# Another order of the stages in a software-pipelined expert loop, and deeper buffering in the combine after it

## The diff under test

In each turn of the block loop, TensorE's `down` moves from second to last place, VectorE copies `ht` before it gates the next block, and ScalarE takes silu before the weighted copy of `down`'s result. `xo` and `so` get a buffer for each of the eight groups and are loaded by the sync queue, one group of each behind every row load from the ninth on. The planes get four buffers in place of two. The room for this comes from closing the buffers of the earlier phases (`xt_hi`, `xt_lo`, `meta`, `slot_i`) ahead of the expert phase.

```diff
-        FG = 2
+        FG, RP = 2, 4
...
-        pl = sb("pl", [P, 2, TOPK, FG * DM])
-        xo, so = sb("xo", [P, 2, FG * DM]), sb("so", [P, 2, FG * DM])
+        pl = sb("pl", [P, RP, TOPK, FG * DM])
+        xo, so = sb("xo", [P, FGROUPS, FG * DM]), sb("so", [P, FGROUPS, FG * DM])
...
-            for q in range(2):
-                sp.dma_start(xo[:, q, :]..., tok(x_dram)[q]).then_inc(xs_in[q], 16)
-                sp.dma_start(so[:, q, :]..., tok(s_dram)[q]).then_inc(xs_in[q], 16)
+                q = g - EXPERTS // EG
+                if 0 <= q < FGROUPS:
+                    for dst, src in ((xo, x_dram), (so, s_dram)):
+                        sp.dma_start(dst[:, q, :]..., tok(src)[q]).then_inc(xs_in[q], 16)
...
             for q in range(FGROUPS):
-                wait(sp, silu_done, q - 1)
+                wait(sp, silu_done, q - RP + 1)
                 for k in range(TOPK):
-                    sp.dma_start(pl[:, q % 2, k, :]..., tok(y_d[k * T:(k + 1) * T, :])[q]).then_inc(planes_in[q % 2], 16)
+                    sp.dma_start(pl[:, q % RP, k, :]..., tok(y_d[k * T:(k + 1) * T, :])[q]).then_inc(planes_in[q % RP], 16)
...
-                for stage, lag in ((turn_rows, 0), (down, L_D), (hidden, L_H), (turn_hidden, L_U)):
+                for stage, lag in ((turn_rows, 0), (hidden, L_H), (turn_hidden, L_U), (down, L_D)):
...
-                for stage, lag in ((take_rows, 0), (take_down, L_D), (silu, L_H)):
+                for stage, lag in ((take_rows, 0), (silu, L_H), (take_down, L_D)):
...
-                if q + 2 < FGROUPS:
-                    act.dma_start(xo[:, q % 2, :]..., tok(x_dram)[q + 2]).then_inc(xs_in[q % 2], 16)
-                    act.dma_start(so[:, q % 2, :]..., tok(s_dram)[q + 2]).then_inc(xs_in[q % 2], 16)
...
-                for stage, lag in ((gated, L_H), (take_hidden, L_U)):
+                for stage, lag in ((take_hidden, L_U), (gated, L_H)):
```

More of the change, by code:

```diff
@@ L1916, in experts_phase @@
         w_in, rows_in = [sem(f"w_in{i}") for i in range(EXPERTS // EG)], [sem(f"rows_in{i}") for i in range(RX)]
-        sent, planes_in = [sem(f"sent{i}") for i in range(RY)], [sem(f"planes_in{i}") for i in range(2)]
-        xs_in, out_sent = [sem(f"xs_in{i}") for i in range(2)], [sem(f"out_sent{i}") for i in range(2)]
+        sent, planes_in = [sem(f"sent{i}") for i in range(RY)], [sem(f"planes_in{i}") for i in range(RP)]
+        xs_in, out_sent = [sem(f"xs_in{i}") for i in range(FGROUPS)], [sem(f"out_sent{i}") for i in range(2)]
         block = ctx.enter_context(nc.Block())
@@ L1944, in _ @@
                     weights(g)
-            for q in range(2):
-                sp.dma_start(xo[:, q, :].rearrange("p (t d) -> p t d", d=DM), tok(x_dram)[q]).then_inc(xs_in[q], 16)
-                sp.dma_start(so[:, q, :].rearrange("p (t d) -> p t d", d=DM), tok(s_dram)[q]).then_inc(xs_in[q], 16)
+                q = g - EXPERTS // EG
+                if 0 <= q < FGROUPS:
+                    for dst, src in ((xo, x_dram), (so, s_dram)):
+                        sp.dma_start(dst[:, q, :].rearrange("p (t d) -> p t d", d=DM), tok(src)[q]).then_inc(xs_in[q], 16)
             for r in range(RY):
@@ L1951, in _ @@
             for q in range(FGROUPS):
-                wait(sp, silu_done, q - 1)
+                wait(sp, silu_done, q - RP + 1)
                 for k in range(TOPK):
-                    sp.dma_start(pl[:, q % 2, k, :].rearrange("p (t d) -> p t d", d=DM),
-                                 tok(y_d[k * T:(k + 1) * T, :])[q]).then_inc(planes_in[q % 2], 16)
+                    sp.dma_start(pl[:, q % RP, k, :].rearrange("p (t d) -> p t d", d=DM),
+                                 tok(y_d[k * T:(k + 1) * T, :])[q]).then_inc(planes_in[q % RP], 16)
             for q in range(2):
@@ L2035, in _ @@
                 wait(act, out_sent[q % 2], 16 * (q // 2))
-                act.activation(res[:, q % 2, :], pl[:, q % 2, 0, :], ACT.Silu).then_inc(silu_done, 1)
+                act.activation(res[:, q % 2, :], pl[:, q % RP, 0, :], ACT.Silu).then_inc(silu_done, 1)
                 act.wait_ge(added, q + 1)
                 act.dma_start(tok(out)[q], res[:, q % 2, :].rearrange("p (t d) -> p t d", d=DM)).then_inc(out_sent[q % 2], 16)
-                if q + 2 < FGROUPS:
-                    act.dma_start(xo[:, q % 2, :].rearrange("p (t d) -> p t d", d=DM), tok(x_dram)[q + 2]).then_inc(xs_in[q % 2], 16)
-                    act.dma_start(so[:, q % 2, :].rearrange("p (t d) -> p t d", d=DM), tok(s_dram)[q + 2]).then_inc(xs_in[q % 2], 16)
         @block.vector
@@ L2081, in _ @@
             for q in range(FGROUPS):
-                dve.wait_ge(planes_in[q % 2], 64 * (q // 2 + 1))
-                dve.tensor_tensor(pl[:, q % 2, 0, :], pl[:, q % 2, 0, :], pl[:, q % 2, 1, :], ALU.add).then_inc(near_done, 1)
+                dve.wait_ge(planes_in[q % RP], 64 * (q // RP + 1))
+                dve.tensor_tensor(pl[:, q % RP, 0, :], pl[:, q % RP, 0, :], pl[:, q % RP, 1, :], ALU.add).then_inc(near_done, 1)
                 dve.wait_ge(near_done, q + 1)
                 dve.wait_ge(far_done, q + 1)
-                dve.tensor_tensor(pl[:, q % 2, 0, :], pl[:, q % 2, 0, :], pl[:, q % 2, 2, :], ALU.add).then_inc(both_done, 1)
+                dve.tensor_tensor(pl[:, q % RP, 0, :], pl[:, q % RP, 0, :], pl[:, q % RP, 2, :], ALU.add).then_inc(both_done, 1)
                 dve.wait_ge(silu_done, q + 1)
-                dve.wait_ge(xs_in[q % 2], 32 * (q // 2 + 1))
-                dve.tensor_tensor(res[:, q % 2, :], res[:, q % 2, :], so[:, q % 2, :], ALU.mult).then_inc(gated_done, 1)
+                dve.wait_ge(xs_in[q], 32)
+                dve.tensor_tensor(res[:, q % 2, :], res[:, q % 2, :], so[:, q, :], ALU.mult).then_inc(gated_done, 1)
                 dve.wait_ge(gated_done, q + 1)
-                dve.tensor_tensor(res[:, q % 2, :], res[:, q % 2, :], xo[:, q % 2, :], ALU.add).then_inc(added, 1)
+                dve.tensor_tensor(res[:, q % 2, :], res[:, q % 2, :], xo[:, q, :], ALU.add).then_inc(added, 1)
         @block.gpsimd
@@ L2104, in _ @@
             for q in range(FGROUPS):
-                pool.wait_ge(planes_in[q % 2], 64 * (q // 2 + 1))
-                pool.tensor_tensor(pl[:, q % 2, 2, :], pl[:, q % 2, 2, :], pl[:, q % 2, 3, :], ALU.add).then_inc(far_done, 1)
+                pool.wait_ge(planes_in[q % RP], 64 * (q // RP + 1))
+                pool.tensor_tensor(pl[:, q % RP, 2, :], pl[:, q % RP, 2, :], pl[:, q % RP, 3, :], ALU.add).then_inc(far_done, 1)
 def recurrent_layers(nc, x, w_xg, w_bcdt, conv_bc, dt_prm, prm, w_out, f0_gate, f0_up, f0_down,
@@ L2120, in recurrent_layers @@
         ident, causal = sb(ctx, "ident", [P, P]), sb(ctx, "causal", [P, P])
-        xt_hi, xt_lo = sb(ctx, "xt_hi", [P, KT, T], F32R), sb(ctx, "xt_lo", [P, KT, T], F32R)
+        feat = ctx.enter_context(ExitStack())
+        xt_hi, xt_lo = sb(feat, "xt_hi", [P, KT, T], F32R), sb(feat, "xt_lo", [P, KT, T], F32R)
         constants_phase(nc, ident, causal)
@@ L2136, in recurrent_layers @@
             layernorm_phase(nc, "ln1", None, ident, xt_hi, xt_lo, x=x1_sb, xn_dram=xn1)
-        meta, slot_i = sb(ctx, "meta", [P, NT, 3 * TOPK]), sb(ctx, "slot_i", [P, NT, TOPK], mybir.dt.int32)
+        meta, slot_i = sb(feat, "meta", [P, NT, 3 * TOPK]), sb(feat, "slot_i", [P, NT, TOPK], mybir.dt.int32)
         router_phase(nc, xt_hi, xt_lo, w_router, ident, meta, slot_i, expert_d)
         attention_phase(nc, xt_hi, xt_lo, w_qkv, b_qk, b_v, w_o, b_o, ident, s1, meta, slot_i, xn1, sorted_d)
+        feat.close()
         experts_phase(nc, f1_gate, f1_up, f1_down, expert_d, sorted_d, ident, planes, x1, s1, out)
```

## The program it belongs to

```python
gate_up = jnp.einsum('TD,EDF->TEF', x, gate_up_proj)
g, u = jnp.split(gate_up, 2, axis=-1)
gated = u * jax.nn.silu(g)
next_states = jnp.einsum('TEF,EFD->TED', gated, down_proj)
next_states = (next_states * router_weights[..., None]).sum(axis=1)
...
g = _silu(_L1_ffn_ref(xn, L1_ffn_gate, L1_ffn_gate_up_proj, L1_ffn_down_proj))
x = x + s * g
```

## Baseline

| | |
|---|---|
| median of 3 runs (lowest to highest) | 2018.82 us (2016.5 to 2021.18) |
| the profiled execution's own time, and its span | 2017.87 us, 2016.1 us |
| expert weights first issued | 1721.78 us into the span |
| blocks in steady state | up to about 1958 us |
| first planes issued by the sync queue | 1963.48 us |
| busy over the whole span | PE 84%, VectorE 68%, ScalarE 70%, GpSimd 46% |

### Its profile

How to read it: one execution, slowest core, us unless ns; L and a number is a source line. 1 busy time by engine, 2 the same in 40 slices (tenths; PEclk the granted TensorE clock), 3 DMA queues, 4 the chain that set the end, 5 groups by cost and what they waited for, 6 DMA issues and landing times. The chain is left out here.

```text
span 2016.1 us, 41125 instructions
## 1 busy us (share of the span) xinstructions
PE 1685.1 (84%) x11559; PEld 1393.7 (69%) x11559; DVE 1373.5 (68%) x3085; ACT 1419.5 (70%) x2650; POOL 934.5 (46%) x933
## 2 busy tenths in 40 slices
PE   4997379999999999999999999534999998577760
PEld 3886258888888888888888888523666665455540
DVE  5333768988899888998889988555866856222224
ACT  4333369999999999999999999321867867344430
POOL 0001027767777677776777767501224224244432
PEclk9998689999999999999999999756999999899995
DMA  3004821111111111111111111311333333853318
GB/s 105 11 21 117 234 55 44 48 43 33 42 43 47 43 33 42 43 47 43 33 42 43 47 33 30 114 59 46 74 81 91 85 74 80 239 154 101 101 59 265
DMA packets 155547, 148.33 MB, mean 74 GB/s; under 512 B 53175, under 2 KB 137918, under 8 KB 155330
## 3 DMA queue, kind: packets, MB, share of 16 engines
q1 hardware_dynamic: 127330, 107.63, 20.0%
q10 hardware_dynamic: 19728, 20.38, 3.4%
q0 software_dynamic: 8400, 19.29, 2.8%
HBM read 90.79 MB, written 47.91 MB: 69 GB/s over the span
## 5 line engine op out<-in xcount | busy, mean ns | idle before, releaser
L985 DVE SCALAR_TENSOR_TENSOR ssm_y<-ssm_px,ssm_prm,ssm_y 128x511 f32<-128x511 f32 (+2 forms) x384 | 286.6, 746 | 14.9 <-ACT ssm_y L906 5.9
L1091 POOL TENSOR_TENSOR ssm_h_lo<-ssm_t,ssm_h_hi 128x512 fp32r<-128x512 f32 x128 | 165.7, 1294 | 96.2 <-ACT ssm_h_hi L952 96.2
L1079 POOL TENSOR_TENSOR ssm_t<-ssm_t 128x384 f32<-128x384 f32 x128 | 129.7, 1014 | 131.0 <-DVE ssm_t L1039 130.9
L1003 DVE SCALAR_TENSOR_TENSOR ssm_m_t<-ssm_pd,cb_m 128x512 f32<-128x512 f32 x256 | 175.2, 684 | 12.2 <-ACT ssm_pd L926 11.4
L1575 ACT ACTIVATE at_pe_<-at_sc,at_nm 128x128 f32<-128x128 f32 (+3 forms) x256 | 136.3, 546 | 49.0 <-DVE at_nm L1657 45.5
L926 ACT ACT_TABLE_LOAD x128 | 164.2, 1283 | 2.3
L1097 POOL TENSOR_TENSOR sq_acc<-sq_acc,ssm_sq 128x512 f32<-128x512 f32 x128 | 165.6, 1294 | 0.1
L913 ACT ACT_TABLE_LOAD x127 | 162.9, 1283 | 2.2
L1085 POOL TENSOR_TENSOR ssm_t<-ssm_t,ssm_sg 128x512 f32<-128x512 f32 x128 | 164.1, 1282 | 0.1
L2102 POOL DMA_INDIRECT planes<-moe_y,moe_oid x95 | 92.9, 978 | 147.7 <-ACT moe_y L2027 147.4
L926 ACT ACTIVATE ssm_pd<-ssm_pd 128x512 f32<-128x512 f32 x256 | 149.0, 582 | 7.9 <-PE ssm_pd L828 2.4
(11 more groups left out here) (336 smaller groups left out, 5227.4 us busy)
## 6 DMA issues: line engine op xcount, KB each, us to landing
ssm_er<-ecum SPq DMA_DIRECT2D x256, 96.0 KB, 2.7
sorted<-blank ACTq DMA_DIRECT2D x1, 12730.0 KB
moe_xr<-sorted SPq DMA_DIRECT2D x23, 536.0 KB, 4.0
at_stack<-at_split SPq DMA_DIRECT2D x192, 64.0 KB, 2.3
ssm_w_raw<-in_w_xg SPq DMA_DIRECT2D x16, 512.0 KB, 3.6
moe_pl<-planes SPq DMA_DIRECT2D x32, 256.0 KB, 4.8
ssm_wo_raw<-in_w_out SPq DMA_DIRECT2D x16, 257.0 KB, 3.1
moe_w<-in_f_gate SPq DMA_DIRECT2D x8, 384.0 KB, 5.6
```

What stands on the lines that cost most here:

```text
L985: dve.scalar_tensor_tensor(y[:, j % 2, i:SEQ], px[:, 0:SEQ - i], prm[:, j, 3 - i:4 - i], y[:, j % 2, i:SEQ], ALU.mult, ALU.add).then_inc(t ...
L1003: dve.scalar_tensor_tensor(m_t[:, j % R, e, :], pd[:, :], 1.0, cb_m[:, c:c + CPB, :].rearrange("p c i -> p (c i)"), ALU.min, ALU.mult)\
L1091: pool.tensor_tensor(h_lo[:, j % 2, :], h[:, j % R, :], h_hi[:, j % 2, :].bitcast(F32), ALU.subtract)\
```

## A guess before measuring

The prediction took the blocks to be bound by a serial loop, then by TensorE at about 1.8 us a block. Its terms, 56 - 5 + 10, made about 60 us less: 1960 us, range 1945 to 1983.

## Measured

Run time went down by 4.7%.

The changed kernel takes 1925.08 us (median of 4 runs, 1922.14 to 1927.16) beside 2018.9 us before (4 runs, 2016.5 to 2021.18): ratio 0.9534, 95% interval 0.9516 to 0.9553, 93.8 us less. The profiled execution took 1926.84 us with a span of 1925.0 us, 91.1 us less than the span before. Of that, the blocks give nearly all. From the first product of `hidden` to the end of the last `y` copy they lasted 230.1 us before (1730.31 to 1960.42) and 145.0 us after (1730.84 to 1875.85). The combine behind them, from that copy to the end, fell from 55.7 to 49.2 us. The blocks start 0.5 us later.

The account below looks back on a forecast made before the run.

Parts of the forecast that it names:

- the copy no longer standing behind the gating: Expert blocks: VectorE's copy of ht goes ahead of the same turn's gating, one of the moves said to open the loop.
- TensorE's own chain of 1.67 us: Expert blocks: time from the start of down to the end of the row turn, expected to set the pace.
- about 0.15 us a block for the register loads: Expert blocks: register loads of every fourth block were expected to stay, making about 1.8 us a block instead of 2.42.
- 56 less 5: Block stage: about 56 us gained over 95 blocks, less 5 us lost to busy DMA engines in the first groups.
- 95 x 0.6: Expert blocks: 95 blocks, each 0.6 us shorter, given as about 56 us gained.
- GpSimd at about 1 us a block: Expert blocks: GpSimd's time per block, 44.32/46, said to fit below TensorE's pace of about 1.8 us.
- DMA in the first groups: First eight groups of blocks: DMA engines already 87% busy at 251 GB/s, so 5 us of the gain is lost.
- a third more traffic: First eight groups of blocks: a third more than 251 GB/s was said not to be had from DMA.
- The combine: Tail after the blocks: VectorE paces at about 4 us a group, 32 us instead of some 42, 10 us less.
- the risk that transfers eat the gain: Tail: 10 MB of DMA traffic at 236 to 251 GB/s needs about 40 us, which could eat most of the gain.
- The other side: Blocks wait on DMA as long as they did on VectorE, and the tail stays transfer-bound: 2023 us; slower given 0.02.

## Afterwards

### Why the prediction was right and where it was wrong

**The main cause, shown.** TensorE had waited in every block for VectorE's copy of the turned h, because down stood ahead of hidden and hidden's silu and gating stood ahead of that copy: one serial loop. The rows of the kernel before show it, from one block's down to the next (hidden starts between them, at 1802.64 us):

```profile
1802.11 0.30 PEld L2002 LDWEIGHTS moe_py<-moe_wd,moe_ht 96*128 96x128 f32 x2 [0.81 <-issue]
...
1803.50 0.25 ACT L2020 ACTIVATE moe_sg<-moe_ph 128x96 f32<-128x96 f32 x1 [0.18 <-PE moe_ph L1990]
1803.78 0.26 DVE L2068 TENSOR_TENSOR moe_h<-moe_ph,moe_sg 128x96 f32<-128x96 f32 x1 [1.80 <-ACT moe_sg L2020]
...
1803.95 0.28 DVE L2073 COPY moe_ht<-moe_pt 96x128 f32<-96x128 f32 x1
...
1804.36 0.69 PE L2002 MATMUL moe_py<-moe_wd,moe_ht 96*128 x2 [0.58 <-DVE moe_ht L2073]
```

The new order on TensorE and ScalarE opens it. A block falls from 2.25 us, 2.42 us with the register loads, to 1.42 us, and the block stage from 230.1 to 145.0 us. The three orders alone, with the old loads, took 1935.0 us; the loads alone, with the old orders, 2009.3 us; the kernel before took 2018.1 us beside them. Both of the orders are needed: with ScalarE's old one alone put back the kernel took 1962.5 us, with TensorE's alone 1981.2 us.

**The direction and the mechanism held.** The prediction said that the loop would come apart and that TensorE would set the pace, and TensorE is then busy for all of a 38 us window in the middle of the blocks and waits for no engine in it. In one point the mechanism was told too broadly: it gave a part to the copy no longer standing behind the gating. With VectorE's old order put back alone the kernel took the same 1925.0 us. That order is worth 30 us only where TensorE and ScalarE keep their old ones (2009.3 us with the new loads and all three old orders, 1979.4 us with VectorE's new order added); once down has moved behind hidden there is time for either.

**The step that failed: "TensorE's own chain of 1.67 us", "with about 0.15 us a block for the register loads, which stay: about 1.8 us".** This is the price of a block once TensorE sets the pace. It measured 1.42 us, with the register loads in it. Three parts make up the 0.40 us between them:

- The 1.67 us ran to the end of the row turn's record. The next matmul starts before that end: after a row turn of 0.38 us the next one starts 0.22 us from its start. That is 0.16 us.
- Down to the next matmul was taken as 0.53 us, read where down had been waiting. It is 0.43 us where it has not. In the kernel before, the weight load of down and its matmul start at the same moment after the wait (1802.11 us); after, the load starts 0.10 us ahead of the matmul (1802.10 and 1802.20 us).
- The register loads did not stay, which is the remaining 0.14 us. 7.5 us of idle in 23 waits became none. They came back where TensorE waits for another engine again: 8.2 us with TensorE's and ScalarE's old orders, 4.4 us in 15 waits with ScalarE's old order alone. That the sequencer runs ahead of a TensorE that does not wait, and loads the registers meanwhile, fits all of these, but is inferred.

Over 95 blocks 0.40 us is 38 us. The block stage became 85.1 us shorter, where 51 were forecast (56 less 5), so 34 us more; the rest, some 4 us, went into the end of the stage, where the last block drains, and into single blocks of up to 1.5 us (145.0 us in all, against 95 x 1.42 + 5.3 = 140.2 us). The forecast's product 95 x 0.6 is 57 and not 56, which changes nothing.

TensorE's new pace leaves GpSimd close behind it. The prediction put GpSimd at about 1 us a block, its busy time; but the last three scatters, whose rows are ready, start 1.28 us apart (1875.13, 1876.41 and 1877.69 us), so it has 0.14 us a block to spare.

**DMA in the first groups: 5 us forecast, 5.3 us measured,** as waits for weights, at 311 GB/s. The size agrees partly by luck: the forecast had blocks of 1.8 us and ruled out a third more traffic, while the blocks between the waits took 1.42 us and a quarter more was moved. In two other executions in which TensorE waits for no engine (the orders alone, and VectorE's old order put back) these waits were 4.7 and 3.1 us.

**The combine: 10 us forecast, 6.5 us measured** (55.7 to 49.2 us). The forecast had VectorE set the pace once four groups are in flight, about 4 us a group, with the risk that transfers eat the gain. Pacing by VectorE held, and transfers did not eat the gain. But a group took 4.4 us and not 4, because seven of VectorE's 32 operations grow from 0.69 us to between 1.2 and 1.75 us where GpSimd adds beside them (three grew before): 27.8 us busy, where 32 operations at 0.69 us would be 22.1. And the stretch from the last `y` copy to the first planes issued grew from 3.1 to 4.1 us, since the last copies now come closer together than GpSimd sends them out.

**The other side,** that the x and s loads and the faster weight traffic hold up the blocks as long as VectorE did, did not come. With the x and s loads among blocks of the old order TensorE's waits were the old ones to 0.1 us, and under the new order the waits for DMA came to 5.3 us where those for VectorE had been 55.0 us.

### What to carry to other kernels

In a software pipeline with a fixed order on each engine, write down each loop from a stage back to itself, and count what the other engines do between the two ends: a stage costs time only where that is less than its latency. Moving one stage can close a new loop on another engine, so orders are changed and tried together (down last, but silu behind its copy, kept 37 of the 94 us from coming). To price an engine that will be saturated, read start to start in a stretch where it already runs without waits; here durations (0.38 us where the next matmul starts after 0.22), and gaps read behind a wait (0.53 us for 0.43), came out too long.

### What the runs showed of the hardware

- **VectorE and GpSimd in SBUF.** A two-input operation on VectorE, here the multiplication by `s`, that starts while GpSimd adds ends 0.54 us after GpSimd does (1898.91 + 1.26 = 1900.17 and 1899.20 + 1.51 = 1900.71 us), where 0.69 us is its time alone. It looks as if it waited for the other to end rather than both being slowed. The other way round, GpSimd additions that start while VectorE is at work took 1.50, 1.55 and 1.76 us, where 1.26 us is the time of those that VectorE's start follows. The Trainium skill, page "SBUF — State Buffer", section "Who interferes with whom", states that a VectorE instruction with two SBUF inputs contends with a GpSimd instruction that reads SBUF, and that the later one blocks. This trace agrees on which of the two waits; why 0.54 us and not the whole 0.69 us follow GpSimd's end, it does not show.
- **Weight loads ahead of matmuls.** The Trainium skill, page "TensorE: Matmul & The Clock Gate", section "Step-by-step: what each phase is for", says that weight loads are pulled ahead of matmuls in flight. The rows agree: down's load starts 0.10 us ahead of its matmul in the packed order (1802.10 and 1802.20 us), and with it when down had waited (1802.11 us for both).
- **A full DMA side.** The prediction took a third more traffic in the first groups as not to be had; a quarter more was: 311 GB/s at a busy share of 1.09, against 251 GB/s at 0.87 before.
